# A VectorE comparison tile as eight two-scalar instructions in place of two with a broadcast tensor

### Which function is being tuned?

```python
def reference(x, src, dst, edge_attr_32, node_vec, ...):
    h = jnp.maximum(_layernorm(x), 0.0)
    edge_input = concat([h[src], h[dst], edge_features, coord[src], coord[dst]])
    messages = silu(edge_input @ mW1 + mb1) @ mW2 + mb2
    aggregated = segment_sum(messages, dst, num_segments=50000)
    u = silu(concat([h, aggregated, coord]) @ uW1 + ub1)
    return x + _layernorm(h + u @ uW2 + ub2, ln_gamma, ln_beta)
```

### What was edited?

Each half of `match` is written by four instructions, one for each tile of 128 nodes, in place of one for four tiles. The base stays a scalar of each partition; the message row's destination, until now a tensor operand broadcast over the 128 nodes, becomes a second scalar of each partition. The two operations and their order, the waits and the signal to TensorE (on the last instruction of a half) stay.

```diff
-                    tiles = slice(half * HALF, (half + 1) * HALF)
-                    V.scalar_tensor_tensor(match[k.half][0:WINDOW, tiles, :], iota[0:WINDOW, tiles, :],
-                                           const[0:WINDOW, bass.ds(C_BASE + N_TILES * k.n, 1)],
-                                           msg_in[k.half][0:WINDOW, tiles, H:H + 1].broadcast_to([WINDOW, HALF, P]),
-                                           ALU.add, ALU.is_equal).then_inc(match_ready, 1)
+                    for j in range(half * HALF, (half + 1) * HALF):
+                        last = V.tensor_scalar(match[k.half][0:WINDOW, j, :], iota[0:WINDOW, j, :],
+                                               const[0:WINDOW, bass.ds(C_BASE + N_TILES * k.n, 1)],
+                                               msg_in[k.half][0:WINDOW, j, H:H + 1], ALU.add, ALU.is_equal)
+                    last.then_inc(match_ready, 1)
```

### What does the profiler show before the change?

One profiled execution on the slowest core, in us unless ns is written; L12 is line 12 of the kernel. 1 busy time (PEld: TensorE's weight loads), 2 busy tenths in 40 slices (PEclk: granted clock), 3 DMA queues, 4 the chain that ended last, 5 costly groups with the idle time before them and its releaser, 6 DMA issues.

```text
span 624.3 us, 16215 instructions
## 1 busy us (share of the span) xinstructions
PE 589.4 (94%) x3713; PEld 454.2 (73%) x3760; DVE 589.3 (94%) x2087; ACT 545.3 (87%) x1201; POOL 396.0 (63%) x397
## 2 busy tenths in 40 slices
PE   2879999999999999999999999999999999999991
PEld 1346787787787787787787787787787787787771
DVE  5846999999999999999999999999999999999986
ACT  1588999999999999999999999999999999999762
POOL 6777776767677767766676766766666766761000
PEclk9999999999999999999999999999999999999996
DMA  5546676766776766776666776766776776674332
GB/s 154 203 138 170 189 198 183 225 205 187 206 216 190 214 207 184 222 209 191 208 212 190 208 212 190 212 208 192 208 211 187 210 214 192 209 211 130 103 120 107
DMA packets 92208, 119.04 MB, mean 191 GB/s; under 512 B 20250, under 2 KB 65749, under 8 KB 92168
## 3 DMA queue, kind: packets, MB, share of 16 engines
q1 hardware_dynamic: 64868, 44.03, 24.7%
q10 hardware_dynamic: 14756, 48.66, 21.5%
q0 software_dynamic: 12544, 25.92, 18.3%
HBM read 79.63 MB, written 38.70 MB: 190 GB/s over the span
## 4 chain that ended last, share of the span: by engine, by line
PE 84%; POOL 6%; DVE 3%; issue 3%; DMA 1%; ACT 0%; SPq 0%; ACTq 0%; POOLq 0%; DVEq 0%
PE ps_hid L626 13%; PE ps_upd L638 13%; PE ps_hid L623 12%; PE ps_e L580 8%; PE ps_t L591 6%; PE ps_upd L640 6%; PE ps_t L568 6%; PE ps_e L544 6%; PE ps_e L548 6%; PE ps_e L545 6%; POOL ends_in L483 6%; DVE centred L920 1%; DVE stats L909 1%; PE ps_f L556 1%; DVE y_out L957 0%
## 5 line engine op out<-in xcount | busy, mean ns | idle before, releaser
L483 POOL DMA_INDIRECT ends_in<-in_rows,end_idx x392 | 394.8, 1007 | 168.8 <-issue 158.3
L715 ACT ACTIVATE ends_norm<-ends_in,minus,rstd 128x128 f32<-128x128 f32 x392 | 160.5, 483 | 3.2 <-DVE minus L1083 2.9
L715 ACT ACTIVATE x_norm<-x_in,minus,rstd 128x128 f32<-128x128 f32 x392 | 155.7, 483 | 0.0
L626 PEld LDWEIGHTS ps_hid<-match,msg_in 113*128 113x128 f32 x784 | 102.0, 191 | 48.2 <-issue 27.6
L961 DVE SCALAR_TENSOR_TENSOR y_out<-centred,rstd,x_beta 128x128 f32<-128x128 f32 x372 | 110.3, 339 | 0.1
L920 DVE SCALAR_TENSOR_TENSOR centred<-ps_upd,stats,gamma_row 128x128 f32<-128x128 f32 x392 | 106.6, 342 | 0.0
L638 PE MATMUL ps_upd<-w_out,hidden_n 128*128 128x128 f32 x784 | 103.6, 275 | 0.0
L626 PE MATMUL ps_hid<-match,msg_in 113*128 113x128 f32 x784 | 103.5, 275 | 0.0
L623 PE MATMUL ps_hid<-h_t,w_node 128*128 128x512 f32 x196 | 100.4, 593 | 0.0
L638 PEld LDWEIGHTS ps_upd<-w_out,hidden_n 128*128 128x128 f32 x784 | 95.3, 192 | 0.0
L909 DVE BATCH_NORM_STATS2 stats<-ends_in 128x6 f32<-128x256 f32 x196 | 69.8, 419 | 19.7 <-DMA ends_in<-in_rows,end_idx 19.7
(11 more groups left out here) (88 smaller groups left out, 669.2 us busy)
## 6 DMA issues: line engine op xcount, KB each, us to landing
out<-y_out ACTq DMA_DIRECT2D x48, 512.0 KB
x_in<-in_x_steps ACTq DMA_DIRECT2D x44, 512.0 KB
msg_in<-msgs SPq DMA_DIRECT2D x392, 56.4 KB
msgs<-msg SPq DMA_DIRECT2D x49, 258.0 KB
ends_in<-in_rows,end_idx POOLq DMA_INDIRECT x392
feat_t<-in_attr SPq DMA_DIRECT2D x25, 128.0 KB
x_in<-in_x_steps SPq DMA_DIRECT2D x5, 512.0 KB
feat_t<-coords SPq DMA_DIRECT2D x98, 2.0 KB
```

The costliest lines, as they stand in the source:

```text
L483: nc.gpsimd.indirect_dma_start(out=dst, out_offset=None, in_=rows, in_offset=bass.IndirectOffsetOnAxis(ap=end_idx[s.slot // 2][:, s.slot % ...
L626: last = nc.tensor.matmul(ps_hid[:, cols(j)], msg_in[k.half][0:WINDOW + 1, j, 0:H], match[k.half][0:WINDOW + 1, j, :], start=False, stop=j ...
L715: return nc.scalar.activation(dst, source, function, bias=minus[was][:, c:c + 1], scale=rstd[was][:, c:c + 1])
```

### How fast was the old version?

| | before |
|---|---|
| median of 3 executions | 625.88 us (625.67 to 630.77) |
| profiled execution, its own time | 626.22 us |
| its span in the trace | 624.3 us |
| TensorE (PE) busy | 589.4 us, 94% |
| VectorE (DVE) busy | 589.3 us, 94%, 2087 instructions |
| ScalarE (ACT) busy | 545.3 us, 87% |
| GpSimd (POOL) busy | 396.0 us, 63% |
| `match` group | 98 instructions, 69.3 us busy, mean 745 ns |
| granted TensorE clock | 0.992 of full speed |

### Did it help?

New time over old: 1.0497, so slower.

| | before | after |
|---|---|---|
| median | 626.56 us (10 executions, 625.67 to 630.77) | 658.48 us (10 executions, 657.24 to 659.08) |
| ratio, 95% interval | | 1.0497 [1.0478, 1.0516] |
| span in the trace | 624.3 us | 656.4 us |
| VectorE busy | 589.3 us | 624.9 us |
| TensorE busy | 589.4 us | 601.7 us |

The change makes the kernel 31.9 us slower, well over the 12.7 us that were forecast. Each ratio further on is to the kernel before as it ran beside that run, where its median was 628.10 us (the split alone, no scalar, two tiles an instruction) or 629.16 us (the last two). Single executions of the kernel before at 792.89 us and of the one without scalars at 1058.28 us are slow ones, with a lower granted clock, and stand outside the ratios.

The account below looks back on a forecast made before the run. The prediction took VectorE and TensorE as both full, with VectorE's growth lengthening each step: eight instructions for two add 0.27 us, times 47 steps 12.7 us, giving 638.5 us, 8 times in 10 between 626 and 660 us.

Parts of the forecast that it names:

- Both engines full: Steady stretch: VectorE busy 99.69 us of 100, TensorE 99.58; what VectorE's fixed order gains in length lengthens the step.
- A shorter VectorE would not help: What VectorE loses is mostly caught by full TensorE; free scalars would end near 622 us; faster by over 1%: 0.08.
- Half a nanosecond a column: Match instructions on VectorE: a column costs 0.5 ns where one tensor is read, from copies of 218 and 154 ns.
- The base of one instruction: Each new match instruction on VectorE: 218 ns before its row scalars, the time of a copy of 128 columns.
- The price of a row scalar: Match instructions on VectorE: about 46 ns, from 339 against 293 ns; the second either read along or paying the same.
- 85 ns of overlap: Match on VectorE: starts lie 85 ns closer than an instruction lasts, 0.66 us against 745 ns.
- the two bounds of growth: Match, each step: 0.11 us more if the second scalar is read along, 0.48 us if each pays; 631 and 648 us.
- 47 steps: The pipeline has about 47 steady steps, all on the path; times 0.27 us gives 12.7 us.
- The range: Whole kernel: 8 times in 10 between 626 and 660 us; slower by over 1%: 0.70.
- a column at 1 ns: Match on VectorE: if a column costs about 1 ns, another 24 us come on top, the range's top and beyond.
- The central figure: Whole kernel: 638.5 us, 12.7 us more, from 0.27 us a step.

Follow-up runs that it names:

- the last two: Changed kernel with two tiles an instruction and 64 memsets moving VectorE's code: 629.76 us, 1.001; changed kernel with only each step's second half two tiles wide: 642.20 us, 1.0192.

### Why was the prediction wrong?

The cause of the loss: the match takes 2.05 to 2.09 us of VectorE in each step where it took 1.32 us, because it is cut into eight instructions that start 0.26 us apart. Cutting the old operation into eight, with nothing else changed, gave 660.06 us, 1.051 of the kernel before as it ran beside it; the changed kernel has 658.48 us, 1.050. With the new operation in four instructions of two tiles each (the second tile of each pair compared with the destinations of the first, and VectorE's code moved so that no stall stood in its loop) the time was back at 1.001 of the kernel before. In the median the match grew from 1.32 to 2.05 us and the step from 11.70 to 12.43 us, 0.73 us both.

- **Both engines full, so that VectorE's gain in length goes one to one into the step: right.** VectorE was busy 99.69 us of 100 and stayed there (99.73), while TensorE fell from 99.58 to 95.70, and the step grew by the 0.73 us that the match did.
- **A shorter VectorE would not help: right.** With both scalars replaced by immediates (the kernel then computes no match) the eight instructions became four of 128 and two of 256 columns, they took 0.95 us, and the time was 0.998 of before [0.9951, 1.0009], with TensorE busy 100.00 us of 100.
- **Half a nanosecond a column: right.** The forecast took 0.5 ns from two copies. In the new operation 128 more columns cost 283 - 217 = 66 ns without scalars, 0.52 ns each. The Trainium skill, "VectorE: DVE Perf Modes", section "Mode 2×_2P — use both read ports for one tensor", says the same of 4-byte `tensor_scalar` between SBUF tiles: two elements a cycle, as only one tensor is read. The trace agrees; the old operation, with two tensors, takes 745 ns for 512 columns and 340 ns for 128, 1.05 ns a column.
- **The base of one instruction: right.** 218 ns were taken from the copy; with no row scalar the new operation took 217 ns. The Trainium skill, "VectorE: DVE Perf Modes", section "Side-by-side: where the cycles go for N=2048 bf16", has about 150 cycles of start and decode, at 0.96 GHz. An estimate by it is (150 + 64) / 0.96 = 223 ns, and the trace agrees within 3%.
- **The price of a row scalar: the step that failed.** The prediction took 46 ns for the first from the difference of two other operations, one with a scalar and two tensors and one with two tensors. It then let the second be free or cost 46 ns, and put its figure midway between the two. The runs show 279 - 217 = 62 ns for one, whichever of the two is kept, and 344 - 279 = 65 ns for the other. The sum then is 217 + 62 + 65 = 344 ns an instruction, 57 ns over the middle of 264 and 310: 42 of them are the second scalar, taken as half free, and 16 the first. Less 85 ns of overlap, 344 ns is 0.26 us a start, 2.07 us a step, 0.75 us over before; x 47 = 35 us, 662 us, against 658.5 measured. The match was put at 1.59 us a step and had to be 2.07.
- **Two smaller errors in the sum.** The middle of the two bounds of growth, 0.11 and 0.48 us, is 0.295 and not 0.27 us; it would have given 640 us. And 47 steps are some too many: the first two grew not at all (13.05 and 13.09 us before, 12.55 and 12.93 after), nor did the last but one.
- **The range.** That the range from 626 to 660 us holds the median is luck: its upper end was put there for a column at 1 ns, which did not happen; the dear scalars filled it instead. The central figure gave 12.7 us where 31.9 were measured, under half.

So what reading one tensor fewer saves (128 columns at 1.05 - 0.52 ns, 68 ns) is about what the second scalar costs (65 ns): an instruction of 128 columns takes 340 ns in the old form and 344 ns in the new. The change swaps two nearly equal prices. Beside its columns an instruction of the old form, with its one scalar, takes 0.26 - 0.13 = 0.13 us of start distance, and that is paid six times more in each step: 0.8 us by this estimate, 0.73 measured.

### What carries over to other kernels?

Before a tensor operand is turned into a row scalar, count instructions: a row scalar holds one value for each partition, so it forces one instruction for each tile with values of its own, and each of them pays its own base and, in this operation, about 63 ns a scalar. The half-priced columns pay for that only in wide instructions. Here 128 columns save 68 ns; with 256 columns an instruction the kernel kept its old time, but the match needs other destinations for each 128. Price each scalar by a row of the same operation, not by the difference of two others. Where two engines are both full, as here, a longer one costs its growth in full, and a shorter one can give nothing.

### What did the runs show of the hardware that was not expected?

- **A loop of VectorE can stall at its turn, most likely by where its code lies.** With the match in four instructions of 256 columns and two scalars the kernel took 687.86 us, VectorE stood still for 5.5 to 7.3 us at each of eight turns (50.4 us), and an instruction queue moved 67 packets in place of 27. With 64 tiny memsets ahead of the loop the same steps took 629.76 us with 27 packets; that run was on another chip, and its extra tile can also move others in memory. The Trainium skill, "Runtime: NRT & Kernel Launch", section "Instruction fetch mechanics", says that a taken branch whose target is outside the two blocks of code that an engine holds has to fetch it first; the eight stalls and their packets agree, as does their absence once the code was moved. Which of the blocks the loop crossed no run here shows.
- **The stall cost more than itself, and TensorE lost its clock behind it.** The two spans differ by 686.6 - 626.9 = 59.7 us, 9.3 over the idle time. Of these, 6.6 us are longer waits of VectorE for transfers (gathered rows 22.7 us against 19.8, message rows 8.4 against 4.7) and 0.6 us waits for TensorE (0.9 against 0.3). How much of them goes back to the clock is not shown. In the stalled kernel (stretch, length, TensorE busy, granted clock, DMA share, GB/s):

```profile
187.00:189.00 2.00, 0.00 (x0) 1.00 0.62 169
189.00:191.00 2.00, 0.00 (x0) 0.91 0.53 152
191.00:193.00 2.00, 0.00 (x0) 0.50 0.48 90
193.00:195.00 2.00, 1.47 (x7) 0.50 0.71 218
195.00:197.00 2.00, 2.00 (x5) 0.50 0.92 284
197.00:199.00 2.00, 2.00 (x17) 0.88 0.27 66
```

  The clock fell to 0.50, which is 1.2 GHz, while TensorE stood idle, and rose towards 2.4 GHz again once it worked. The first eight products with `match` lasted 2.07 us at that level, where eight take 1.05 us at the full clock:

```profile
193.53 2.07 PE L626 MATMUL ps_hid<-match,msg_in 113*128 113x128 f32 x8 [6.79 <-DVE match L936]
```
- **Single records of the new operation are stretched.** Its median is 344 ns, but its mean 364 and its longest 560 ns, where the old operation of the same width stays between 331 and 352 ns. The eight starts take 2.05 us in the median and 2.06 on average over the steady steps, so it cost a step 0.01 us or so. The cause was not tried.
